# Router weights transposed later, and layer-norm standardising moved from ScalarE to GpSimd in a transformer block

### Which function is being tuned?

```python
sa, ca, ga, sb, cb, gb = (silu(c) @ wmod) in six parts          # one set per batch
h = layernorm(x) * (1 + ca) + sa
h = rmsnorm(h, norm_w); q, k, v = h @ Wq, h @ Wk, h @ Wv        # 16 heads of 64
q, k = head_rmsnorm(q, q_gamma), head_rmsnorm(k, k_gamma)
sim = tanh(q @ k.T / 50) * 50 * 64 ** -0.5
x = x + ga * (softmax(sim) @ v) @ Wo
h = layernorm(x) * (1 + cb) + sb
idx, w = route(h)                     # sigmoid scores, 2 of 4 groups, 4 of 16 experts
x = x + gb * (sum of w * expert(h) + shared_expert(h))          # silu-gated MLPs
```

### Which lines change?

The four activations that standardise the input of the first layer norm (head 1) and the four of the second (head 4) become GpSimd tensor-scalar operations, placed ahead of GpSimd's copy of that head's probabilities. The copy of the upper half into the projections' input (head 3) also goes to GpSimd. The input is held in two sets of buffers that alternate by batch, so the two copies into `hV` (head 7) go away; the buffers number four as before. On TensorE the transposes of the router's weights at head 8 move from ahead of the Q and K projection to behind the scores, next to their use; VectorE's copy of them moves from ahead of V's lower half to behind it.

```diff
-        hQ = [sb(f"hQ{i}", [P, SEQ], F32R) for i in range(2)]
-        hV = [sb(f"hV{i}", [P, SEQ], F32R) for i in range(2)]
+        hX = [[sb(f"hX{a}{i}", [P, SEQ], F32R) for i in range(2)] for a in range(2)]
...
@@ GpSimd, after the product with gam @@
+                    if h == 1 and batch(b + 1):
+
+                        pool.wait_ge(nb1_rdy, b + 2)
+                        for t in range(NT):
+                            nc.gpsimd.tensor_scalar(xh[:, t, :], x_in[:, t, :], hn[:, 0, NW + t:NW + t + 1],
+                                                    nb1[:, t:t + 1], ALU.mult, ALU.add).then_inc(xh_rdy, 1)
+                    if h == 4 and batch(b - 1):
+
+                        pool.wait_ge(nb2_rdy, b)
+                        for t in range(NT):
+                            nc.gpsimd.tensor_scalar(xh[:, t, :], x1[:, t, :], rs2[:, t:t + 1], nb2[:, t:t + 1],
+                                                    ALU.mult, ALU.add).then_inc(x1_rdy, 1)
                     if live(b, h):
...
                     if h == 3 and batch(b + 1):
 
-                        if live(b, h, 12):
-                            hold(pool, qk_ps, HEADS * b + h + 13)
+                        if b >= 1:
+                            hold(pool, v_ps, HEADS * b)
                         pool.wait_ge(hQ_up, b + 2)
-                        nc.gpsimd.tensor_tensor(hQ[1][:], aux[:], upQ, ALU.subtract).then_inc(hQ_rdy, 1)
+                        nc.gpsimd.tensor_scalar(hX[(b + 1) % 2][0][:], upQ, 1.0, 0.0, ALU.mult,
+                                                ALU.add).then_inc(hQ_hi, 1)
+                        nc.gpsimd.tensor_tensor(hX[(b + 1) % 2][1][:], aux[:], upQ, ALU.subtract).then_inc(hQ_rdy, 1)
...
@@ ScalarE @@
-                        act.wait_ge(nb1_rdy, b + 2)
-                        for t in range(NT):
-                            nc.scalar.activation(xh[:, t, :], x_in[:, t, :], ACT.Identity, scale=hn[:, 0, NW + t:NW + t + 1],
-                                                 bias=nb1[:, t:t + 1]).then_inc(xh_rdy, 1)
...
-                    if h == 4 and batch(c):
-
-                        act.wait_ge(nb2_rdy, b)
-                        for t in range(NT):
-                            nc.scalar.activation(xh[:, t, :], x1[:, t, :], ACT.Identity, scale=rs2[:, t:t + 1],
-                                                 bias=nb2[:, t:t + 1]).then_inc(x1_rdy, 1)
...
-                    if h == 3 and batch(b + 1):
-
-                        act.wait_ge(hQ_up, b + 2)
-                        nc.scalar.activation(hQ[0][:], upQ, ACT.Copy).then_inc(hQ_hi, 1)
...
-                    if h == 7 and batch(b + 1):
-
-                        if live(b, h, 8):
-                            act.wait_ge(v_ps, HEADS * b + h + 9)
-                        act.wait_ge(hQ_rdy, b + 2)
-                        for part in range(2):
-                            nc.scalar.activation(hV[part][:], hQ[part][:], ACT.Copy).then_inc(hV_rdy, 1)
...
@@ TensorE @@
-                    if h == FFN0 + 1 and batch(c):
-
-                        pe.wait_ge(cs_rdy, b)
-                        for t in range(NT):
-                            last = nc.tensor.transpose(C16[0:2 * E, t * P:(t + 1) * P],
-                                                       cs[:, t].rearrange("p a e -> p (a e)"), ident16[:])
-                        last.then_inc(ct_ps, 1)
                     if h == 2 and batch(c):
                         output_projection(b, 6, PAIRS)
...
-                        mm3(proj_banks(b)[0][:], part(hQ, slice(i * P, (i + 1) * P)),
+                        mm3(proj_banks(b)[0][:], part(hX[(s + 12) // HEADS % 2], slice(i * P, (i + 1) * P)),
                             part(wqkv_sb, g, slice(0, 2 * GW))).then_inc(qk_ps, 1)
...
-                        if h == 8:
-                            pe.wait_ge(hV_rdy, 2 * (b + 2))
...
-                        mm3(proj_banks(b)[1][:, 0:GW], part(hV, slice(i * P, (i + 1) * P)),
+                        mm3(proj_banks(b)[1][:, 0:GW], part(hX[(s + 8) // HEADS % 2], slice(i * P, (i + 1) * P)),
                             part(wqkv_sb, g, slice(2 * GW, 3 * GW))).then_inc(v_ps, 1)
...
+                    if h == FFN0 + 1 and batch(c):
+
+                        pe.wait_ge(cs_rdy, b)
+                        for t in range(NT):
+                            last = nc.tensor.transpose(C16[0:2 * E, t * P:(t + 1) * P],
+                                                       cs[:, t].rearrange("p a e -> p (a e)"), ident16[:])
+                        last.then_inc(ct_ps, 1)
                     if ffn and tile:
                         spread(b, tile)
...
@@ VectorE @@
-                    if h == FFN0 + 1 and p == 3:
+                    if h == FFN0 + 1 and p == 4:
                         dve.wait_ge(ct_ps, b)
                         V.tensor_copy(cT_sb[0:2 * E, :], C16[0:2 * E, 0:SEQ]).then_inc(cT_rdy, 1)
```

More of the change, by code:

```diff
@@ L327, in block_kernel @@
         qk_ev = sem("qk_ev")
-        hV_rdy = sem("hV_rdy")
         v_ev = sem("v_ev")
```

### Where does the old version spend its time?

One profiled execution on the slowest core, in us unless ns is written; L12 is line 12 of the kernel. 1 busy time (PEld: TensorE's weight loads), 2 busy tenths in 40 slices (PEclk: granted clock), 3 DMA queues, 4 the chain that ended last, 5 costly groups with the idle time before them and its releaser, 6 DMA issues. The chain is left out here.

```text
span 1207.8 us, 26437 instructions
## 1 busy us (share of the span) xinstructions
PE 1003.5 (83%) x10284; PEld 673.2 (56%) x10284; DVE 894.2 (74%) x1903; ACT 931.1 (77%) x1306; POOL 904.7 (75%) x673
## 2 busy tenths in 40 slices
PE   2558788779998899879998899888998899968867
PEld 1335455556655566556655566555665666555534
DVE  4865767687868888777877788778776788676746
ACT  1469987797878888897879898788888888776611
POOL 2689999697878887797878897797877888875200
PEclk9789999999999999999999999989999999989979
DMA  5001000100010000100010000100000000100000
GB/s 194 0 18 28 19 19 19 36 19 19 19 45 2 19 18 20 45 19 18 19 41 6 18 20 18 45 19 19 19 19 19 19 19 19 37 18 19 1 18 9
DMA packets 19644, 30.09 MB, mean 25 GB/s; under 512 B 2112, under 2 KB 14400, under 8 KB 19392
## 3 DMA queue, kind: packets, MB, share of 16 engines
q1 hardware_dynamic: 19520, 28.40, 8.7%
HBM read 9.52 MB, written 2.10 MB: 10 GB/s over the span
## 5 line engine op out<-in xcount | busy, mean ns | idle before, releaser
L429 POOL TENSOR_SCALAR ph<-pr 128x2048 f16<-128x2048 f32 x128 | 243.3, 1901 | 176.4 <-ACT pr L480 176.3
L1057 DVE TENSOR_TENSOR pl<-pr,ph 128x2048 f16<-128x2048 f32 x128 | 338.2, 2642 | 12.7 <-POOL ph L429 12.7
L480 ACT ACTIVATE pr<-pr 128x1024 f32<-128x1024 f32 x256 | 271.4, 1061 | 0.0
L471 ACT ACTIVATE pr<-S 128x1024 f32<-128x1024 f32 x256 | 261.4, 1021 | 8.1 <-PE S L628 6.7
L627 PE MATMUL S<-QK 128*128 128x512 f16 x512 | 198.5, 388 | 47.0 <-ACT pr L471 39.2
L658 PE MATMUL O<-Vh,ph 128*128 128x65 f16 x2048 | 205.1, 196 | 5.6 <-DVE O_sb L1070 5.6
L659 PE MATMUL O<-Vl,ph 128*128 128x64 f16 x2048 | 205.2, 195 | 0.0
L660 PE MATMUL O<-Vh,pl 128*128 128x65 f16 x2048 | 205.2, 196 | 0.0
L658 PEld LDWEIGHTS O<-Vh,ph 128*128 128x128 f16 x2048 | 191.5, 99 | 15.1 <-issue 9.5
L659 PEld LDWEIGHTS O<-Vl,ph 128*128 128x128 f16 x2048 | 190.3, 100 | 12.0 <-issue 3.4
L628 PE MATMUL S<-QK,KS 128*128 128x512 f16 x512 | 195.9, 383 | 0.0
(11 more groups left out here) (212 smaller groups left out, 2061.7 us busy)
## 6 DMA issues: line engine op xcount, KB each, us to landing
KS<-QK SPq DMA_DIRECT2D x64, 256.0 KB, 3.7
x_in<-in_x SPq DMA_DIRECT2D x8, 256.0 KB, 2.9
x<-in_x SPq DMA_DIRECT2D x8, 256.0 KB, 3.4
out<-hb SPq DMA_DIRECT2D x8, 256.0 KB, 2.7
pr<-in_wqkv SPq DMA_DIRECT2D x1, 1536.0 KB, 8.6
OT<-in_wg SPq DMA_DIRECT2D x1, 576.0 KB, 11.2
OT<-in_wu SPq DMA_DIRECT2D x1, 576.0 KB, 12.1
wd_sb<-in_wd SPq DMA_DIRECT2D x1, 576.0 KB, 13.1
```

The costliest lines, as they stand in the source:

```text
L429: nc.gpsimd.tensor_scalar(ph[:, h % 2].rearrange("p a q -> p (a q)"), pr[:, h % 2].rearrange("p a q -> p (a q)"), 1.0, 0.0, ALU.mult, ALU. ...
L471: nc.scalar.activation(pr[:, k, 2 * u:2 * u + 2, :], (S[:, 0:2, :], S[:, 0:3:2, :])[u], ACT.Tanh, scale=QSCALE * QSCALE / SOFTCLAMP).then_ ...
L480: nc.scalar.activation(half, half, ACT.Exp, scale=SOFTCLAMP * DH ** -0.5).then_inc(exp_d, 1)
L1057: V.tensor_tensor(pl[:, h % 2], pr[:, h % 2], ph[:, h % 2], ALU.subtract).then_inc(plo_rdy, 1)
```

### How long did it take before?

| | before |
|---|---|
| median of 3 runs | 1214.73 us (1212.73 to 1215.84) |
| profiled execution | 1209.52 us, of which span 1207.8 us |
| mean granted clock of TensorE | 0.966 |
| TensorE busy | 1003.5 us (83%) |
| ScalarE busy | 931.1 us (77%) |
| GpSimd busy | 904.7 us (75%) |
| VectorE busy | 894.2 us (74%) |

### What happened to the run time?

The edit saved 0.98% of the run time.

The kernel after the change took 1202.43 us (median of 4 runs, 1201.98 to 1203.96) against 1214.85 us before (1212.73 to 1215.84): ratio 0.9902, 95% interval 0.989 to 0.9915, so 12.4 us faster. The profiled execution after took 1203.96 us (span 1202.2 us, mean granted clock 0.957). The two traces differ by only 5.6 us: the profiled execution of before was one of its shortest, that of after the longest of its four.

The account below looks back on a forecast made before the run. No single engine was taken as the bound: TensorE tightest in heads 1 to 3, ScalarE and GpSimd nearly full from head 3 to 8. Net 1.8 - 1.9 - 0.9 = -1.0 us a batch, about -7 us: 1208 us, range 1195 to 1224.

Parts of the forecast that it names:

- a cost of 1.8 us on GpSimd: Heads 3 and 4: upper-half copy (0.62 us) and standardising (1.2 us) lengthen GpSimd's full stretch by 1.8 us a batch.
- a gain of 1.9 us from the late transposes: Head 8: TensorE no longer loses 2.9 us a batch before the router's transposes; 1.9 us credited, as VectorE's copy comes later.
- a gain of 0.9 us in heads 1 to 3: Heads 1 to 3: ScalarE 1.6 us earlier, TensorE with 1.87 us of slack; half returned, 0.9 us a batch.
- ScalarE's relief: About 5.7 us a batch taken from ScalarE; in heads 3 and 4 it buys little, because GpSimd sets the pace.
- half of TensorE's slack: Heads 1 to 3: TensorE busy 19.13 of 21.00 us, slack 1.87 us; half should return, 0.9 us a batch.

### Why was the prediction right, and which terms were mis-sized?

The forecast was 1208 us (7 us faster), range 1195 to 1224; the kernel took 1202.4 us. Direction and range held. The sum came from three terms a batch: a cost of 1.8 us on GpSimd, a gain of 1.9 us from the late transposes, a gain of 0.9 us in heads 1 to 3. All three came near what the traces show, and each in part by luck.

**The main cause is that TensorE no longer stands still at head 8, and this needed two parts of the change together.** Before, TensorE waited 2.9 us in each of seven batches for the router's weights, ahead of projections that did not need them. With everything of the change but the late transposes the kernel took 1217.8 us, 0.3% slower than before; with the late transposes too, 1202.4. But the late transposes alone brought only 1208.6 us: then ScalarE ran without a pause through heads 7 and 8, and its two copies of the input for V, 1.15 us, set the end. Late transposes with alternating input buffers, which need no such copies, and with no work moved to GpSimd took 1198.9 us, against 1212.6 for the kernel before beside it: these two parts alone bring at least the whole gain. In the traces heads 8 and 9 together went from 18.56 us a batch to 17.36 with the first part and 16.28 with both; the change without the late transposes, its copies for V gone too, left them at 18.39. VectorE's copy of the transposed weights moved together with the transposes in every run, so what its place alone is worth is not shown.

**The sum of the term for the late transposes was near (forecast 1.9 us a batch, measured 18.56 - 16.28 = 2.28 us), but not for the forecast's reason.** The forecast took the wait of 2.9 us less a new wait for the copy of the transposed weights, and named no other condition. The new wait did come (8.8 us in seven batches, 1.26 each, against 0.43 before). But the late transposes alone gave 1.2 us of the 2.28; the other 1.1 us came with the copies for V gone, which the forecast counted under ScalarE's relief that "buys little". And in eight of the twelve batches of two traces of before TensorE's granted clock fell behind the wait: head 8 took 9.2 us at clock 1.00 and 9.9 to 10.6 at 0.83 to 0.87, a net loss of 0.7 to 0.9 us with head 9 counted in. That loss is in the measured term and was not in the forecast.

**The cost of GpSimd's added work came out near by two errors that cancel: forecast 1.8 us a batch, measured 24.66 to 26.29 = 1.63 us in heads 3 to 5.** The piece was mis-sized: a 128-wide standardising took GpSimd 0.45 us, not the 0.30 us drawn from wider operations, four of them 1.75 us, so the added work is 0.62 + 1.75 = 2.37 us. Against batches of before at full clock (23.75 us) heads 3 to 5 grew by 2.4 to 2.7 us, so GpSimd does set the pace there. The mean grew by less, because in three of the six batches of before head 4 or head 5 had lost clock and heads 3 to 5 took up to 2.4 us longer, a relief that the forecast did not have. With the second norm and the upper-half copy back on ScalarE the kernel took 1196.1 us against 1202.4, so this part of the change cost 6 us. In that kernel TensorE waits 2.6 us for ScalarE in head 4 and mostly loses its clock (0.64 to 0.80 in five of six traced batches, head 4 at 8.3 to 9.6 us); with the work on GpSimd head 4 takes 7.4 us in every one of those batches. ScalarE's relief thus buys something, but less than the work costs.

**The term for heads 1 to 3 was wrong in its reason: forecast 0.9 us in each batch, as half of TensorE's slack.** The traces show 0.2 us a batch in the steady state and 3.8 us once, in the second batch (29.42 to 25.63 us for heads 0 to 2). ScalarE's and TensorE's timelines of before, second batch, head 1:

```profile
211.57 1.65 ACT L498 ACTIVATE xh<-x_in,nb,hn 128x128 f32<-128x128 f32 x4 [3.35 <-DVE nb L985]
```

```profile
213.75 0.58 PE L612 MATMUL M<-wqkv_sb,hV 128*128 128x256 f32 x1 [3.92 <-ACT qk L534]
```

ScalarE had stood 3.35 us waiting for the norm's bias, with the copy of the projections' result (`qk<-M`) queued behind it, and TensorE stood 3.92 us for that copy. On GpSimd the same wait (1.19 us) holds nothing that TensorE needs next. The mean over six batches, 0.83, was near 0.9 by accident, and it leaves out the first batch, where heads 0 to 2 grew by 1.8 us. Putting that norm back on ScalarE alone took 1206.5 us, with an interval that overlaps the whole change's, so this gain is likely but not shown by the times.

**Two figures were misread, neither of them a term of the sum.** A batch was put at 125.6 us; in the trace of before only the first batch (122.6 us) comes near that, and with the pipeline full a batch takes 136 to 138 us before and 134 to 136 after. ScalarE's relief was put at 5.7 us a batch; its busy time fell by 34.3 us in all, 4.3 us for each of eight batches.

**What stays open is half of the difference.** The traces of before and after differ by 5.6 us, the timed medians by 12.4. In these two traces batches 2 to 7 gained 8.6 us and the last 2.0; the first lost 3.2, and the stretches ahead of the first head and behind the last lost 1.8. Executions of the kernel before spread over 1208.5 to 1218.2 us, those after over 1202.0 to 1204.0. In the kernel with late transposes, no copies for V and ScalarE doing the rest, executions spread over 1197.0 to 1205.6, and the slowest was the traced one: it lost its clock in heads 4 and 5 of nearly all batches, and its mean granted clock was 0.957, against 0.963 to 0.969 in the other three. So lost clock in these heads can make the 8 us of spread. Of 20 executions of before, too, the shorter ones have the higher mean clock (0.962 to 0.966 in the five shortest, 0.956 to 0.960 in the five longest). That lost clock lengthens them is likely but was not traced, as both traces of before fell on short executions.

### What carries over to other kernels?

An in-order engine that waits for something whose user comes later can be mended by moving the wait next to that user, but look at who runs without a pause once it is mended: here the next limit, two copies on ScalarE, ate half of the gain (1.1 of 2.3 us a batch) until they went too. Moving work to an engine that already starts its next instruction without a wait lengthens that stretch by what the work costs (here 2.47 us for 2.37 us of work from head 3's copy to head 4's), even if another engine there is just as full. A wait of TensorE is to be priced with the slower clock that can come behind it, unless another engine sets the pace of that stretch anyway. And a term that comes out near is not yet a term that was right: here two errors cancelled in one, and a second cause filled up another.

### What did the runs show of the hardware?

TensorE's granted clock fell behind idle times of 2 to 3 us in some batches of the same execution and not in others: behind the 2.9 us wait at head 8, matmuls of 512 columns started 0.42 to 0.43 us apart in one batch of the kernel before and 0.23 us apart in the next, which are the two levels of 1.2 and 2.4 GHz. The Trainium skill, "TensorE: Matmul & The Clock Gate", section "HAM oscillation — how this bites in real kernels", describes a kernel that pays for each wait for a transfer with a restart at the lower clock; the traces agree for eight of twelve batches of the kernel before (head 8 at 9.9 to 10.6 us) and not for the other four (9.2 us). Where GpSimd sets the pace the loss can be nearly free, as the windows of heads 4 and 5 after the change show:

```profile
651.53:658.96 7.43, 5.19 (x34) 3.30 (x34) 5.08 (x13) 5.40 (x8) 7.25 (x7) 1.00 0.01 2
658.96:666.59 7.63, 6.34 (x71) 4.89 (x70) 7.39 (x16) 4.25 (x7) 7.46 (x7) 0.78 0.03 6
```

Head 5 lost clock in all eight batches (0.57 to 0.78). In batches 2 to 7 it took 7.63 us at 0.78 and 7.85 at 0.57 to 0.64, where it took 7.63 to 7.94 at full clock before. In the first and the last batch it was not free: 8.22 and 8.42 us, against 7.44 and 7.45 before at full clock. Nor was it in the kernel before, where head 5 at 0.81 took 9.13 us with GpSimd as busy (7.46 us) as at full clock. So in these runs the loss is free only where what GpSimd waits for still comes in time.

GpSimd's own instructions stretch while VectorE subtracts for the lower half: the same 512-wide tensor-scalar took 0.62 us or 2.54 us, and whichever instruction stood there took the two extra microseconds. In head 7 after the change it was a subtraction that takes 1.17 us elsewhere:

```profile
678.60 2.43 DVE L1046 TENSOR_TENSOR pl<-pr,ph 128x2048 f16<-128x2048 f32 x1
678.97 3.08 POOL L469 TENSOR_TENSOR qks<-qk,qks 128x512 f16<-128x512 f32 x1
```

All 49 tensor-scalars of about 2.5 us in the trace after ran beside such a subtraction, and of the 77 at 0.62 us one did. The Trainium skill, "GPSIMD Engine Reference", section "1. Specifications", says that GpSimd shares its SBUF interfaces with VectorE and contends with its instructions that have two SBUF inputs; VectorE's subtraction has two, and the trace agrees. So about two of the 7.3 to 7.5 us that GpSimd was busy in heads 4 and 5 before the change are such stretching, and its free time there was less than its own work suggests.
